# A transformer block on eight cores: new order of the self stage, PSUM banks in rotation, tail placed anew, key and query projection by row tiles

## Chip, cores and metric

The kernel runs on the 8 cores of one Trainium2 chip. Each core has two of the 16 batch rows and runs the same program; no core talks to another. The metric is the device time of the slowest core, in microseconds.

## What is computed

A block with self attention, cross attention to a context and a gated feed forward, each after a layer norm with gain and bias, each with a residual. x is (16, 112, 320), the context (16, 375, 192); there are 20 heads of 16 and the inner width of the feed forward is 1280. All is float32.

```python
h1 = _ln(x, n1_g, n1_b)
x = _attn(h1, h1, q1, k1, v1, o1_w, o1_b, heads) + x
h2 = _ln(x, n2_g, n2_b)
x = _attn(h2, context, q2, k2, v2, o2_w, o2_b, heads) + x
h3 = _ln(x, n3_g, n3_b)
proj = h3 @ ff_w1 + ff_b1
a, g = jnp.split(proj, 2, axis=-1)
ff = a * jax.nn.gelu(g, approximate=False) @ ff_w2 + ff_b2
return ff + x
```

_attn is softmax(q k^T / 4) v over the heads, then the output weights and bias.

## The kernel before

All is written out by hand: five instruction queues (SP for loads, TensorE, ScalarE, VectorE, GpSimd) run in the order of the code and wait for one another by semaphores. The names of the two batch rows of a core are member 0 and member 1.

PSUM has eight banks, b0 to b7; Sa is the pair b0 and b1, Sb the pair b2 and b3, Fa b4 and b5, Fb b6 and b7. Each piece of work that goes through PSUM is a use with a name. The table USES (line 54) lists them in TensorE's order: name, bank or pair, and the uses whose readers must have emptied the bank. claim (line 124) checks this order and issues those waits on TensorE; fill and empty count on two semaphores per bank. So the table says which reader TensorE waits for, and the four engine blocks at the end of the file (lines 500, 749, 941, 1049) say in which order each engine works. A wait on TensorE holds all that stands behind it in its queue.

**Start.** SP loads x, the identity, then the joined key and query weights wkq by columns (load_columns, line 228): the 448 first columns in two transfers (448 and 112 KB, first_keys_loaded), then the other 192 in two. TensorE runs bf16 warm-up products (keep_busy), turns the normalised x (norm_turn, uses n00 and n01), then project_keys_queries(i) (line 289) makes one block after the other, kq0 to kq4, each summing three row tiles of 128, 128 and 65 rows. Blocks 0 to 3 are 128 columns wide, block 4 is two products of 64 columns. VectorE copies keys and ScalarE queries out, masked by parity.

**Self stage.** Names by member b: v0, v1 values; ma, mc the products for the maxima of the scores and of the last group; tm0b the turn of the maxima, which ScalarE rounds (L720) and VectorE splits (L882) into a bias for the scores; sd, se the scores with this bias added by a product with row_of (L362, L365); ScalarE takes exponentials (L730); pd, pe probabilities times values (L407), with the sum of the row beside; ta, tb turns of heads (L435), VectorE divides (L889, L891); tc the return of heads (L445); o0b output product (L303), VectorE adds the residual (L903) and takes the statistics (L810 to L814); n1b turns the normalised rows. Context keys c (L311) and context values w (L303) of the cross stage do not depend on any of this and are put between as filling.

**Cross stage.** A cycle k is one group of four heads of a member, ten in all. For each head row r there is a product for the maxima (cross_max, L374, use x{k}r{r}, 32 rows by 375 columns) which VectorE reduces (L866) to one column; tm1k turns them (L347). cross_scores(k, half) (line 377) writes the scores of two rows (L386 bias, L393 scores) and carries the maxima of cycle k + 2 along: one ahead of the scores, one between the first and the second third. cross_values(k) is L421. In the cycles 2 to 9 of the maxima, rows 2 and 3 go to b4 and b5, and rows 0 and 1 to b4 and b5 behind them; b6 and b7 alternate between turns, values, queries and filling.

**Tail.** feed_up (L474, L482) makes the two halves of the up projection for one unit, ScalarE takes the gelu (L746), VectorE gates (L920), feed_down (L495) sums up in acc0 and acc1. Some units are done for member 0 alone while member 1 still turns heads, adds its residual and its norm (L820, L822, L830). GpSimd takes the power for the norm (L1042) and adds the last bias to x (L1047).

## Time and profile before

| | us |
|---|---|
| two timed runs | 141.01 and 145.11, median 143.06 |
| profiled execution | 139.6 |
| its span on the slowest core (core 2) | 137.8 |
| spans of all cores | 137.2 to 137.8 |
| TensorE matmuls busy | 128.0 |
| VectorE, ScalarE, GpSimd busy | 64.3, 43.7, 8.2 |

The profile is of one execution. The span is from the first to the last instruction of a core, and 1.8 us lie around it. Times in the rows are counted from the span's start. A float32 product is recorded as two matmuls, so the counts in the rows are twice those of the code where the data is float32. PE is TensorE, PEld its loads of weights, DVE VectorE, ACT ScalarE, POOL GpSimd. The name in brackets behind an idle time is what ended it. A row of the view by stretch has start and end, length, then for PE, PEld, DVE, ACT and POOL the busy time with the count in brackets, the granted TensorE clock as a share of 2.4 GHz, the busy share of the DMA engines and GB/s.

### The profile page before, as it was taken

The page shows a single profiled execution, that of the slowest core. Times are in us where ns is not written, and L with a number is a line of the kernel's source. Part 1 is how long each engine was busy: PE and PEld are TensorE (multiplying, and loading weights), DVE is VectorE, ACT ScalarE, POOL GpSimd, SP SyncE. Part 2 cuts the span into 40 slices and gives each one's busy share as a digit, 9 for nine tenths or more (in the row PEclk, how much of TensorE's full clock was granted, in tenths as well). Part 3 has the DMA queues.
Part 4 walks back from the last instruction along what each step waited for, and adds up shares of the span by engine and source line. Part 5 has one row for each costly group of instructions (what it writes and reads, how often), then busy time and mean ns, then how long its engine had stood idle before and what let it go on. Part 6 is the DMA issues. An engine that isn't in the chain of part 4 may idle for free.

```text
span 137.8 us, 3231 instructions; the slowest of 8 cores (137.2 to 137.8 us)
## 1 busy us (share of the span) xinstructions
PE 128.0 (93%) x1359; PEld 93.2 (68%) x1359; DVE 64.3 (47%) x176; ACT 43.7 (32%) x102; POOL 8.2 (6%) x19
## 2 busy tenths in 40 slices
PE   5989979899899999989999999999999799999991
PEld 2459545575575755568877777688887698788860
DVE  5852076107615448776477778572154612111111
ACT  4022610640153142256555555254420102210110
POOL 0650000000001000100000000040000300000000
DMA  4899999999930000000000000000000000001001
GB/s 109 162 297 226 256 286 421 259 225 195 296 114 0 0 0 5 0 0 7 0 0 5 0 5 0 5 0 5 0 0 7 0 0 0 0 0 46 0 0 42
DMA packets 5888, 10.24 MB, mean 74 GB/s; under 512 B 1132, under 2 KB 5170, under 8 KB 5490
## 3 DMA queue, kind: packets, MB, share of 16 engines
q1 hardware_dynamic: 5602, 9.88, 28.0%
q8 instruction: 11, 0.18, 0.6%
q10 hardware_dynamic: 272, 0.15, 0.4%
q14 instruction: 3, 0.02, 0.0%
HBM read 9.74 MB, written 0.29 MB: 73 GB/s over the span
## 4 chain that ended last, share of the span: by engine, by line
PE 78%; DVE 8%; DMA 5%; issue 2%; ACT 2%; SPq 1%; POOL 1%; DVEq 0%; POOLq 0%
PE ps L474 13%; PE ps L303 11%; PE ps L495 9%; PE ps L374 8%; PE ps L393 6%; PE ps L421 5%; DMA wkq_s<-in_wkq 5%; PE ps L295 4%; PE ps L482 4%; PE ps L311 4%; PE ps L460 3%; DVE mx L866 3%; PE ps L435 2%; PE ps L365 2%; DVE mx L854 2%
## 5 line engine op out<-in xcount | busy, mean ns | idle before, releaser
L730 ACT ACTIVATE probs<-ps 125x672 f32<-125x672 f32 (+2 forms) x28 | 19.3, 703 | 23.9 <-PE ps L393 18.8
L866 DVE TENSOR_REDUCE mx<-ps 112x1 f32<-112x375 f32 x40 | 19.9, 542 | 8.0 <-PE ps L374 7.9
L374 PE MATMUL ps<-k2T,q2T 32*112 32x375 f32 x80 | 20.1, 518 | 1.2 <-DVE mx L866 0.6
L474 PEld LDWEIGHTS ps<-hT,w_s 128*128 128x128 f32 x128 | 17.6, 192 | 1.5 <-issue 0.6
L474 PE MATMUL ps<-hT,w_s 128*128 128x112 f32 (+1 forms) x128 | 18.4, 296 | 0.0
L393 PE MATMUL ps<-q2T,k2T 32*125 32x112 f32 x240 | 16.6, 268 | 0.0
L393 PEld LDWEIGHTS ps<-q2T,k2T 32*125 32x125 f32 x240 | 15.8, 183 | 0.0
L920 DVE SCALAR_TENSOR_TENSOR uT<-ps,b_s,gl 128x112 f32<-128x112 f32 (+1 forms) x16 | 5.1, 357 | 18.9 <-ACT gl L746 18.9
L746 ACT ACTIVATE gl<-ps,b_s 128x112 f32<-128x112 f32 (+1 forms) x16 | 5.2, 374 | 27.3 <-PE ps L482 27.3
L495 PE MATMUL ps<-w_s,uT 128*112 128x320 f32 x40 | 12.4, 444 | 0.7 <-DVE uT L920 0.7
L374 PEld LDWEIGHTS ps<-k2T,q2T 32*112 32x112 f32 x80 | 7.8, 169 | 5.7 <-DVE mx L866 2.9
L495 PEld LDWEIGHTS ps<-w_s,uT 128*112 128x112 f32 x40 | 6.6, 176 | 4.1 <-DVE uT L920 0.9
L1042 POOL TENSOR_TENSOR rstd<-var_eps,neghalf 112x1 f32<-112x1 f32 x6 | 3.5, 577 | 99.1 <-DVE var_eps L814 99.1
L311 PE MATMUL ps<-ctxT,wkv_s 128*128 128x375 f32 (+1 forms) x24 | 8.8, 488 | 0.0
L303 PE MATMUL ps<-wkv_s,ctxT 128*125 128x320 f32 (+1 forms) x24 | 8.0, 454 | 0.0
L421 PE MATMUL ps<-probs,v_s 125*17 125x112 f32 x240 | 7.7, 261 | 0.2
L272 PE MATMUL ps<-warm 128*128 128x512 bf16 x16 | 6.5, 566 | 1.5 <-DVE warm L942 1.5
L847 DVE COPY v_s<-ps 125x320 f32<-125x320 f32 (+1 forms) x5 | 2.5, 490 | 10.1 <-PE ps L303 10.1
L386 PE MATMUL ps<-negmax,row_of 32*125 32x336 bf16 x40 | 7.1, 345 | 0.0
L421 PEld LDWEIGHTS ps<-probs,v_s 125*17 125x17 f32 x240 | 5.2, 97 | 2.4 <-issue 2.2
L295 PE MATMUL ps<-hT,wkq_s 128*128 128x224 f32 (+3 forms) x36 | 6.1, 358 | 0.7 <-DMA wkq_s<-in_wkq 0.7
L295 PEld LDWEIGHTS ps<-hT,wkq_s 128*128 128x128 f32 (+3 forms) x36 | 5.2, 172 | 1.6 <-DMA wkq_s<-in_wkq 1.2
(92 smaller groups left out, 158.9 us busy)
## 6 DMA issues: line engine op xcount, KB each, us to landing
w_s<-in_w SPq DMA_DIRECT2D x1, 2560.0 KB, 14.7
w_s<-in_w SPq DMA_DIRECT2D x1, 1600.0 KB, 23.6
w_s<-in_w SPq DMA_DIRECT2D x2, 640.0 KB, 19.2
wvo_s<-in_wvo SPq DMA_DIRECT2D x1, 640.0 KB
wqo_s<-in_wqo SPq DMA_DIRECT2D x2, 320.0 KB
wkq_s<-in_wkq SPq DMA_DIRECT2D x1, 448.0 KB, 5.2
ctxT<-in_ctx_t SPq DMA_DIRECT2D x2, 187.5 KB, 6.6
wkv_s<-in_wkv SPq DMA_DIRECT2D x1, 320.0 KB, 7.2
```

What stands on the lines that cost most here:

```text
L272: pe.matmul(ps[:, 5, 0:512], warm[:, 0:128], warm[:], start=True, stop=True)
L295: mm = pe.matmul(ps[p:p + m, psum.bank(use), 0:T], wkq_s[0:r, kt, c:c + m], hT[0:r, kt], start=kt == 0, stop=kt == KT - 1)
L303: mm = pe.matmul(ps[0:count, psum.bank(use), 0:D], xT[0:r, kt], w[0:r, kt, w0:w0 + D], start=kt == 0, stop=kt == len(rows) - 1)
L311: mm = pe.matmul(ps[:, psum.bank(use), 0:J], wkv_s[0:r, kt, 128 * m:128 * m + 128], ctxT[0:r, b, kt], start=kt == 0, stop=kt == 1)
L374: mm = pe.matmul(ps[0:N, psum.bank(use), 0:J], q2T[rows_of(r), b, g], k2T[rows_of(r), b, g // 2], start=True, stop=True)
L386: pe.matmul(ps[0:JW, r, 0:JT * N], row_of[rows_of(r), 0:1].broadcast_to([RG, JW]), negmax[rows_of(r), TURNS.index(f"tm1{k}")].unsqueeze(1) ...
L393: mm = pe.matmul(ps[0:JW, r, jt * N:jt * N + N], k2T[rows_of(r), b, g // 2, jt * JW:jt * JW + JW], q2T[rows_of(r), b, g], start=False, sto ...
L421: mm = pe.matmul(ps[RG * r:RG * r + VW, psum.bank(use), 0:N], v2s[:, b, jt, c], probs[0:JW, slot, r, jt * N:jt * N + N], start=jt == 0, st ...
L474: pe.matmul(ps[:, psum.bank(use) + half, j * w:j * w + w], w1_s[:, kt, half * F + 128 * (2 * i + j):half * F + 128 * (2 * i + j) + 128], h ...
L495: mm = pe.matmul(ps[0:N, psum.bank(use), 0:D], uT[:, b, i, j * N:j * N + N], w2_s[:, 2 * i + j], start=first and j == 0, stop=last and j == 1)
L730: psum.empty(act.activation(probs[0:keys, slot_of(name), 2 * half:2 * half + 2, 0:width], ps[0:keys, 2 * half:2 * half + 2, 0:width], ACT. ...
L866: psum.empty(dve.tensor_reduce(mx[:, maxima_of(f"tm1{k}"), r, 0:1], ps[0:N, psum.bank(use), 0:J], AX.X, ALU.max), use)
```

## The change

1. The weights wkq come as three transfers of whole row tiles, each with its own semaphore, instead of four by columns. The projection runs the row tile outermost and the five blocks inside, and starts a row tile once that tile's weights and its columns of both members (columns_ready) are there. Before, it began once all columns were there, and made one block after the other.
2. The self stage has another order on TensorE, VectorE and ScalarE: context keys 1 of member 0 ahead of mc, the values v1 ahead of se0, the transposes of the return of heads of member 1 ahead of the first cross maxima; on VectorE the residual and statistics of member 1 ahead of the cross maxima of cycle 1.
3. In the cross stage b4 to b7 are given out in rotation, to maxima, turns, values and filling alike, and x0 and x1 take banks of the self stage. Both maxima of a half stand ahead of its scores.
4. In the tail the up projection f02 stands around the output product o11 of member 1, ahead of the first down projection, and two down projections move. GpSimd's second bias addition waits until the last normalised rows are written.

The diff, cut to its core:

```diff
-    ("x4r0", "b4", "x4r2"), ("s2b", "Sb", "s1b"), ("x4r1", "b5", "x4r3"), ("pc1", "b7", "q1"), ("x5r2", "b4", "x4r0"),
+    ("x4r0", "b6", "q1"), ("x4r1", "b4", "x4r2"), ("s2b", "Sb", "s1b"), ("pc1", "b7", "x4r3"), ("x5r2", "b5", "tm13"),
...
-                load_columns(0, D + 128, first_keys_loaded)
-                load_columns(D + 128, 2 * D, wkq_loaded)
+                for kt, r in enumerate(ROWS):
+                    sp.dma_start(wkq_s[0:r, kt], wkq[128 * kt:128 * kt + r]).then_inc(wkq_loaded[kt], 16)
...
+                def project_keys_queries(blocks):
+
+                    for i in blocks:
+                        psum.claim(pe, f"kq{i}")
                     for kt, r in enumerate(BIASED):
+                        pe.wait_ge(wkq_loaded[kt], 16)
+                        for b in MEMBERS:
+                            if kt < KT - 1:
+                                pe.wait_ge(columns_ready[b], kt + 1)
+                            else:
+                                psum.wait_emptied(pe, f"n0{b}")
+                        for i in blocks:
+                            use = f"kq{i}"
+                            for p, c, m in KQ_BLOCKS[i]:
+                                mm = pe.matmul(ps[p:p + m, psum.bank(use), 0:T], wkq_s[0:r, kt, c:c + m], hT[0:r, kt],
+                                               start=kt == 0, stop=kt == KT - 1)
+                            if kt == KT - 1:
+                                psum.fill(mm, use)
...
-                    ahead = k + 2 < len(CROSS)
-                    if ahead:
+                    if k + 2 < len(CROSS):
                         cross_max(k + 2, 2 - 2 * half)
+                        cross_max(k + 2, 3 - 2 * half)
...
-                        if ahead and jt == 1:
-                            cross_max(k + 2, 3 - 2 * half)
...
                 heads_return(1, 1)
+                feed_up("f02", (0,))
+                project_out(1, 1)
+                feed_up("f02", (1,))
                 pe.wait_ge(w2_loaded, 32)
                 feed_down(0, 0, first=True)
-                project_out(1, 1)
+                norm_turn(2, 1)
                 feed_down(0, 1)
-                feed_up("f02")
-                norm_turn(2, 1)
-                feed_down(0, 2)
                 psum.wait_emptied(pe, "n21")
                 feed_up("fd3")
                 feed_up("fd4")
+                feed_down(0, 2)
                 feed_down(0, 3)
...
                 norm_rstd(2, 1)
+                pool.wait_ge(z_done, 3 * PB)
                 add_bias(1)
```

What the table and the code order make of TensorE's queue is shown for two places, and of VectorE's for one. First TensorE from the maxima of member 0 (L328) to their turn (L347), before; L311 are context keys, L340 the last maxima:

```order
L328 MATMUL ps<-k1T,q1T 112x112 [waits b2_emptied,b3_emptied,b1_emptied,b0_emptied]
L328 MATMUL ps<-k1T,q1T 112x112 x15
L311 MATMUL ps<-ctxT,wkv_s 128x375 [waits b6_emptied,wkv_loaded,ctx_loaded0]
L311 MATMUL ps<-ctxT,wkv_s 128x375
L340 MATMUL ps<-k1T,q1T 112x112 [waits Sb_emptied,Sa_emptied,b4_emptied]
L340 MATMUL ps<-k1T,q1T 112x112 x7
L311 MATMUL ps<-ctxT,wkv_s 128x375 [waits b7_emptied]
L311 MATMUL ps<-ctxT,wkv_s 128x375
L347 MATMUL ps<-eye,mx 128x112 [waits b4_emptied,doubled,maxima_cleared]
```

And with the change, where the same lines are L334, L317, L346 and L353:

```order
L334 MATMUL ps<-k1T,q1T 112x112 [waits b2_emptied,b3_emptied,b1_emptied,b0_emptied]
L334 MATMUL ps<-k1T,q1T 112x112 x15
L317 MATMUL ps<-ctxT,wkv_s 128x375 [waits b6_emptied,wkv_loaded,ctx_loaded0]
L317 MATMUL ps<-ctxT,wkv_s 128x375
L317 MATMUL ps<-ctxT,wkv_s 128x375 [waits b7_emptied]
L317 MATMUL ps<-ctxT,wkv_s 128x375
L346 MATMUL ps<-k1T,q1T 112x112 [waits Sb_emptied,Sa_emptied,b4_emptied]
L346 MATMUL ps<-k1T,q1T 112x112 x7
L317 MATMUL ps<-ctxT,wkv_s 128x375 [waits b5_emptied]
L317 MATMUL ps<-ctxT,wkv_s 128x375
L353 MATMUL ps<-eye,mx 128x112 [waits b4_emptied,doubled,maxima_cleared]
```

The second block of context keys, which waits for b7, has moved from behind the last maxima to ahead of them; the third stands behind them.

Next TensorE in half 1 of cross cycle 5 and the values behind it, before; L374 are maxima, L386 the bias, L393 the scores, L421 the values:

```order
L374 MATMUL ps<-k2T,q2T 112x375 [waits b4_emptied]
L386 MATMUL ps<-negmax,row_of 125x336 [waits b6_emptied,Sb_emptied]
L386 MATMUL ps<-negmax,row_of 125x336
L393 MATMUL ps<-q2T,k2T 125x112 x2
L374 MATMUL ps<-k2T,q2T 112x375 [waits b5_emptied]
L393 MATMUL ps<-q2T,k2T 125x112 x4
L421 MATMUL ps<-probs,v_s 17x112 [waits b7_emptied,Sb_emptied,Sa_emptied]
L421 MATMUL ps<-probs,v_s 17x112 x11
```

And with the change (L380, L392, L397, L425):

```order
L380 MATMUL ps<-k2T,q2T 112x375 [waits b7_emptied]
L380 MATMUL ps<-k2T,q2T 112x375 [waits b5_emptied]
L392 MATMUL ps<-negmax,row_of 125x336 [waits b5_emptied,Sb_emptied]
L392 MATMUL ps<-negmax,row_of 125x336
L397 MATMUL ps<-q2T,k2T 125x112 x6
L425 MATMUL ps<-probs,v_s 17x112 [waits b6_emptied,Sb_emptied,Sa_emptied]
L425 MATMUL ps<-probs,v_s 17x112 x11
```

The second maxima have moved from between the scores to ahead of them. They wait for the bank that the first maxima of this cycle's half 0 had, and the first ones for another bank.

Last VectorE from the copy of cycle 0's maxima (L876), before; L897 and L898 copy the returned heads, L866 reduces maxima, L882 splits a turn, L903 is the residual and L810 and L812 are the statistics:

```order
L876 COPY mx<-mx 112x4 [waits b4_emptied,b5_emptied,b3_emptied,b2_emptied]
L897 COPY onT<-ps 128x224 [waits b0_filled]
L898 COPY onT<-ps 64x112
L866 TENSOR_REDUCE mx<-ps 112x1 [waits b2_filled]
L882 SCALAR_TENSOR_TENSOR negmax<-rounded,masks,ps 128x112 [waits rounded_done]
L866 TENSOR_REDUCE mx<-ps 112x1 [waits b3_filled]
L866 TENSOR_REDUCE mx<-ps 112x1 [waits b4_filled]
L866 TENSOR_REDUCE mx<-ps 112x1 [waits b5_filled]
L876 COPY mx<-mx 112x4 [waits b4_emptied,b5_emptied,b3_emptied,b2_emptied]
L903 TENSOR_TENSOR x<-ps,x 112x320 [waits b7_filled]
L810 BN_STATS stats<-x 112x6 [waits b7_emptied]
L812 BN_AGGR mv<-stats 112x2 [waits stats_done]
```

And with the change (L877, L904, L809 to L813, L867, L883):

```order
L877 COPY mx<-mx 112x4 [waits b2_emptied,b3_emptied,b1_emptied,b0_emptied]
L904 TENSOR_TENSOR x<-ps,x 112x320 [waits b4_filled]
L809 BN_STATS stats<-x 112x6 [waits b4_emptied]
L811 BN_AGGR mv<-stats 112x2 [waits stats_done]
L813 TENSOR_SCALAR var_eps<-mv 112x1 [waits aggr_done]
L867 TENSOR_REDUCE mx<-ps 112x1 [waits b0_filled]
L883 SCALAR_TENSOR_TENSOR negmax<-rounded,masks,ps 128x112 [waits rounded_done]
L867 TENSOR_REDUCE mx<-ps 112x1 [waits b5_filled]
L867 TENSOR_REDUCE mx<-ps 112x1 [waits b6_filled]
L867 TENSOR_REDUCE mx<-ps 112x1 [waits b7_filled]
L877 COPY mx<-mx 112x4 [waits b6_emptied,b7_emptied,b5_emptied,b0_emptied]
```

The residual and the statistics of member 1 have moved from behind the reductions of cycle 1 to ahead of them and of the split of the first turn; the copies of the returned heads stand further ahead, before the reductions of cycle 0.

## Rows read from the trace of the kernel before

**Rows 1.** Busy time by stretch, self stage and entry into the cross stage.
```profile
15.16:49.70 34.54, 31.91 (x379) 21.00 (x377) 14.43 (x34) 11.53 (x26) 0.55 (x1) 1.00 0.73 195
49.70:66.37 16.67, 15.79 (x158) 10.75 (x157) 11.37 (x30) 6.06 (x15) 0.55 (x1) 1.00 0.01 2
```

**Rows 2.** Order of time, all engines, start to member 0's values: start, length, what, count.
```profile
7.43 1.03 PE L272 MATMUL ps<-warm 128*128 128x512 bf16 x4
...
7.71 0.99 DVE L830 TENSOR_SCALAR hT<-ps,lnc 128x112 f32<-128x112 f32 x3 [0.67 <-PE ps L280]
...
9.12 4.47 PEld L295 LDWEIGHTS ps<-hT,wkq_s 128*128 128x128 f32 x24 [1.16 <-DMA wkq_s<-in_wkq]
...
13.87 0.96 PEld L295 LDWEIGHTS ps<-hT,wkq_s 128*64 128x64 f32 x12 [0.28 <-issue]
...
15.16 1.87 PE L303 MATMUL ps<-wvo_s,hT 128*112 128x320 f32 x6
```

**Rows 3.** Order of time, TensorE, self stage.
```profile
20.35 0.66 PE L340 MATMUL ps<-k1T,q1T 32*112 32x112 f32 x16 [0.88 <-DVE mx L854]
...
27.51 0.26 PE L362 MATMUL ps<-negmax,row_of 32*112 32x112 bf16 x4 [0.59 <-issue]
...
31.09 1.34 PE L303 MATMUL ps<-wkv_s,ctxT 128*125 128x320 f32 x4
...
36.41 0.45 PE L445 MATMUL ps<-eye,on 112*128 112x112 f32 x3
37.55 0.26 PE L362 MATMUL ps<-negmax,row_of 32*112 32x112 bf16 x4 [0.69 <-DVE negmax L882]
```

**Rows 4.** Order of time, VectorE, maxima and divisions in the self stage.
```profile
31.20 2.09 DVE L854 TENSOR_REDUCE mx<-ps 112x8 f32<-112x896 f32 x2 [3.75 <-PE ps L328]
...
35.03 0.26 DVE L889 RECIPROCAL rsum<-ps 112x16 f32<-112x16 f32 x1
...
35.87 0.23 DVE L891 TENSOR_TENSOR on<-ps,rsum 112x64 f32<-112x64 f32 x1
```

**Rows 5.** The same view of VectorE, member 1's residual and statistics.
```profile
56.11 0.48 DVE L903 TENSOR_TENSOR x<-ps,x 112x320 f32<-112x320 f32 x1
...
57.37 0.15 DVE L814 TENSOR_SCALAR var_eps<-mv 112x1 f32<-112x1 f32 x1
```

**Rows 6.** Order of time, TensorE, queries of member 0 and cycle 0.
```profile
46.16 2.23 PE L460 MATMUL ps<-hT,wqo_s 128*128 128x112 f32 x18 [0.23 <-issue]
...
55.59 0.54 PE L374 MATMUL ps<-k2T,q2T 32*112 32x375 f32 x1
...
59.15 0.56 PE L374 MATMUL ps<-k2T,q2T 32*112 32x375 f32 x1 [0.63 <-DVE mx L866]
```

**Rows 7.** The same view of TensorE, cycle 3.
```profile
69.86 0.56 PE L374 MATMUL ps<-k2T,q2T 32*112 32x375 f32 x1
...
70.79 0.47 PE L347 MATMUL ps<-eye,mx 112*128 112x112 f32 x2
71.38 0.56 PE L374 MATMUL ps<-k2T,q2T 32*112 32x375 f32 x1
...
72.64 0.77 PE L421 MATMUL ps<-probs,v_s 125*17 125x112 f32 x24
73.34 0.56 PE L374 MATMUL ps<-k2T,q2T 32*112 32x375 f32 x1
```

**Rows 8.** Order of time, VectorE, first pair of reductions in cycle 3.
```profile
70.77 1.00 DVE L866 TENSOR_REDUCE mx<-ps 112x1 f32<-112x375 f32 x2 [0.70 <-PE ps L374]
```

**Rows 9.** Order of time, TensorE, VectorE and GpSimd, the tail around member 1's norm.
```profile
109.91 1.33 PE L495 MATMUL ps<-w_s,uT 128*112 128x320 f32 x4 [0.72 <-DVE uT L920]
...
107.39 0.84 DVE L820 TENSOR_SCALAR z<-x,mv,rstd 112x64 f32<-112x64 f32 x1 [0.66 <-POOL rstd L1042]
108.15 0.43 DVE L822 TENSOR_SCALAR z<-x,mv,rstd 112x320 f32<-112x320 f32 x1
...
107.32 0.86 POOL L1047 TENSOR_TENSOR x<-x,b_s 112x320 f32<-112x320 f32 x1
```

More of the change, by code:

```diff
@@ L287, in member @@
                     return hT[:, :, b * N:b * N + N]
-                def project_keys_queries(i):
-                    use = f"kq{i}"
-                    psum.claim(pe, use)
+                def project_keys_queries(blocks):
+                    for i in blocks:
+                        psum.claim(pe, f"kq{i}")
                     for kt, r in enumerate(BIASED):
-                        for p, c, m in KQ_BLOCKS[i]:
-                            mm = pe.matmul(ps[p:p + m, psum.bank(use), 0:T], wkq_s[0:r, kt, c:c + m], hT[0:r, kt],
-                                           start=kt == 0, stop=kt == KT - 1)
-                    psum.fill(mm, use)
+                        pe.wait_ge(wkq_loaded[kt], 16)
[11 more added lines that the diff above has]
+                                psum.fill(mm, use)
                 def tokens(use, xT, w, w0, rows, count):
@@ L510, in _ @@
                 pe.wait_ge(pv_cleared, 1)
-                for b in MEMBERS:
-                    psum.wait_emptied(pe, f"n0{b}")
-                for i in range(3):
-                    project_keys_queries(i)
-                pe.wait_ge(wkq_loaded, 32)
-                for i in range(3, 5):
-                    project_keys_queries(i)
+                project_keys_queries(range(5))
                 pe.wait_ge(wvo_loaded, 48)
@@ L831, in norm_columns @@
                                                 lnc[0:r, n, kt, 0:1], lnc[0:r, n, kt, 1:2], ALU.mult, ALU.add)
+                        if n == 0 and kt < KT - 1:
+                            ins.then_inc(columns_ready[b], 1)
                     psum.empty(ins, use)
```

61 lines of the change are left out of this document (30 added, 31 removed), and 52 rows, old and new, of the table USES.

## The prediction

> **What bounds the kernel now.** I read three views. First the busy time by stretch: TensorE has 31.91 us of matmuls in the 34.54 us of the self stage and 15.79 in the 16.67 of the entry into the cross stage, VectorE 14.43 and 11.37 [rows 1]. So TensorE's queue is the path, and an edit gains only what it takes out of TensorE's waits or lets run side by side there: 2.6 us in the one stretch, 0.9 in the other. The granted clock is 1.00 in both, so no term hangs on it. Second, TensorE's own order of time, which shows where these waits stand and what ended them, and how a cross cycle runs. Third, the same of VectorE and GpSimd, for what is late next. I number the ten cross cycles k = 0 to 9. A cycle is half 0 (score rows 0 and 1 of k, maxima rows 2 and 3 of k+2), the turn of the maxima of k+1, half 1 (scores 2 and 3, maxima 0 and 1), then the values of k-1.
>
> **A, the projection by row tiles: -0.3 us.** Before, the first pass starts at 9.12, released by the first 560 KB of weights. The last warm-up matmuls end at 8.46, and VectorE's columns are one record of three from 7.71 to 8.70, so that the first of them is there at about 8.1 [rows 2]. The new first transfer has 320 KB and stands at the same place of SP's queue: at the rate of the 560 KB it lands before 7, and the next two before TensorE comes to them, 2 and 4 us later. So TensorE begins at about 8.4, 0.7 earlier; the warm-up is late next. Against that stands the fifth block, two products 64 columns wide. The 24 wide passes take 13.87 - 9.12 = 4.75 us, 0.198 each; the six pairs of narrow ones take 15.16 - 13.87 = 1.29, where six wide ones would take 1.19 [rows 2]. So a visit to the narrow block costs at least 0.1, and there are three visits for one: +0.2. What the way in costs is hidden among the 24, and no more than 0.15. I count it like the way back, so +0.4, with +0.2 and +0.5 as ends. For A the ends are -0.8 and +0.2. The blocks' results now all come at the end. ScalarE's four query copies and the last heads then start some 0.3 us after the last fill as before, and the values of member 0 (1.8 us) still cover the copies. One DMA fewer stands ahead of the other loads on SP's queue; nothing waits for them.
>
> The Trainium skill (TensorEngine Tiling (Array Packing), Key Properties) speaks against this edit: a change of tiling mode drains the engine, so every one of the four further switches costs something and none can be hidden. By that rule the +0.4 stands; if products of both widths ran on without a drain, it would be 0 and A would be -0.7. The 0.1 over six wide passes is on the rule's side.
>
> **B, the new order of the self stage: -1.0 us.** TensorE stands 0.88 us ahead of the last maxima while VectorE reduces, 0.59 ahead of the second scores of member 0, and 0.69 ahead of the scores of member 1 [rows 3]. A second block of context keys (about 1.3 us) now lies in the first gap and the values of member 1 (1.8) in the second, both work that is done anyway: -1.5. The third gap moves. From the end of member 1's maxima, 31.09, to the return of heads at 36.41 TensorE had 5.3 us; without the 1.3 and 1.8 of values that now stand elsewhere it has 2.2 [rows 3]. In that time VectorE needs 2.09 for the maxima, 0.25 for the copy, and 35.03 to 36.10 for the divisions, 3.4 in all [rows 4]. So 1.1 us of new wait, which decides from the point where VectorE's 3.4 exceed the 2.2, takes the place of the 0.69. Together -1.1; I take -1.0, since ScalarE's copies now follow one another more closely. Ends: -1.6 (the new wait half as long) and -0.3 (one of the two covers fails).
>
> **C, the entry into the cross stage: +0.95 us.** From the first cross maxima at 49.70, the end of the first stretch [rows 1], to half 0 of k = 0 at 55.59 [rows 6] it took 5.9 us. Now VectorE's queue holds between them: the four reductions (from 0.9 after the maxima start, two in 1.00 [rows 8], so 1.9), the copy (0.25), member 1's residual and statistics, moved ahead of the split (56.11 to 57.52, 1.4 [rows 5]), one reduction, the split (0.4), two more reductions (1.0). 0.9 + 1.9 + 0.25 + 1.4 + 0.5 + 0.4 + 1.0 = 6.35. Half 0 waits for the last of these, since row 3 of k = 2 takes the bank of row 2 of k = 1, and all scores stand behind it. TensorE has about 5.2 us of work there, so the wait is some 1.1. The stretch is 0.5 longer, and 0.45 of transposes that stood in it are now ahead of it. Ends: +0.5 and +1.5.
>
> **D, cycles 0 and 1: -1.35 us.** From 55.59 to half 0 of k = 2 at 66.37 they take 10.8 us, with 0.63 of wait ahead of half 1 of k = 0 [rows 1, 6]. A half without waits is 70.79 - 69.86 = 0.93, values are 0.70, a turn is about 0.4 [rows 7], queries 2.2 [rows 6]. 4 x 0.93 + 2 x 0.4 + 0.7 + 2.2, and 1.3 for context keys and 0.45 for the norm's transposes, are 9.2; 0.25 more where TensorE still waits for a reduction or ScalarE's columns: 9.45. Ends: -1.8 and -0.6.
>
> **E, cycles 2 to 5: -1.35 us.** A cycle is 73.34 - 69.86 = 3.48 us. Half 1 starts at 71.38, 1.52 into it, because row 0's maxima take the bank of row 2's, whose reduction starts at 70.77 and is the first of two in 1.00. It lasts 72.64 - 71.38 = 1.26, because row 1 waits for the second [rows 7, 8]. With banks in rotation row 0 waits for nothing and row 1 for row 2's bank, the earlier of the two. Both now stand ahead of the scores, so half 1 still starts at 1.52, but lasts 0.93: 1.52 + 0.93 + 0.70 = 3.15, 0.33 less. With no wait at all it is 0.93 + 0.4 + 0.93 + 0.7 = 2.97; VectorE's work per cycle, four reductions, a split and a copy, some 2.5 us, fits either way. Four cycles: -1.35, ends -2.05 and -0.4.
>
> **F, cycles 6 and 7: +0.25 us.** Turns or returns of heads lie between the halves there, so row 0 has no wait before either; row 1 waits for the second reduction of the pair, about 2.0 into the cycle. That held a part of the scores and now holds all: some 0.12 each, ends 0 and +0.5.
>
> **G, the tail: -0.25 us.** TensorE waits 0.72 for a gate product at 109.91 [rows 9]. With the up projection placed ahead that gate is ready, and member 1's columns are late in its place. GpSimd's bias addition ran from 107.32 for 0.86; beside it VectorE's product of 64 columns took 0.84, the one of 320 behind it 0.43 [rows 9]. The added wait moves the addition behind both, so the normalised rows come about 0.6 earlier; without that cover G would be a loss of 0.3. I count the waits that remain at 0.35 and the split of the up projection at 0.1. Ends: -0.6 and +0.3.
>
> **Sum.** -0.3 - 1.0 + 0.95 - 1.35 - 1.35 + 0.25 - 0.25 = -3.05. The profiled execution took 139.6 us, a span of 137.8 and 1.8 around it, which gives 136.55. The two timed runs, 141.01 and 145.11 with the median 143.06, lie above it. From the middle between the profiled time and the lower of them, 140.3, the same change gives 137.3, and this is my number.
>
> **Rivals.** (1) What A and B bring is given back where VectorE sets the time, from 49.70 to 66.37, and C and D come out at nothing together with them; E, F and G are left: -1.35, so 138.25 on the profile's scale, 139.0 on mine. For it: C already eats most of A and B. Against: the stretched halves of k = 0 and 1 came from banks that are now apart. Chance 0.22. (2) TensorE is rid of nearly all its waits: cycles of 2.97, D at its end, C at +0.5, F at nothing. -0.3 - 1.0 + 0.5 - 1.8 - 2.05 - 0.25 = -4.9, so 135.4. For it: VectorE is idle for a quarter of a cycle. Against: the order has row 1 wait for row 2's bank. Chance 0.25. (3) Slower, lock step. A pair of reductions lasts 1.00, a half 0.93 [rows 7, 8]. Both maxima now stand ahead of the scores; if each pair has to wait for the reductions of the pair before, products and reductions alternate, 0.93 + 1.0 + 0.1 twice, a cycle of 4.05 and +0.57 over 3.48. In the six cycles from k = 2 that is +3.4 in place of E and F, in cycles 0 and 1 about -0.2 in place of D. With A, B, C and G: -0.6 - 0.2 + 3.4 = +2.6, so 142.9. It decides where both banks of a half come late, not one. Against it: the order has one such link in each half. Chance 0.08.
>
> **How the numbers follow.** The forecast has the other 0.45. A change of 2%, 2.8 us, is about what a measurement of this kernel can tell from none. Of the forecast's 0.45 some 0.3 lies beyond it, which with (2) makes 0.55; slower by over 2% is half of (3), 0.04; the rest, 0.41, lies within. The range 134.5 to 141.0 takes in (1) and (2) and the ends of the terms, and leaves most of (3) out.
>
> **What would show it.** A: the first projection pass at 8.3 to 8.6, the last done at about 14.8. B: no wait over 0.2 us ahead of the last maxima and of member 0's second scores, a new one of 0.7 or more ahead of the first return of heads. C: a wait of about 1.1 ahead of half 0 of k = 0. E: cycles of 3.15 with half 1 lasting 0.93. G: the product of 64 columns below 0.3. Cycles over 3.4, or no wait at C, would make the prediction wrong.

## The result, and the profile after

The changed kernel took 137.54 us in the median (136.55 to 156.99), the kernel before 142.52 (139.90 to 148.00) beside it; the ratio is 0.977, with a 95% interval of 0.970 to 0.983. Both medians are over all executions, while the ratio leaves out the slow ones, among them those in which the cores of a die show a lower granted clock. So the kernel is faster, clear of noise; whether by more than 2% is not settled. The number came out as forecast, 137.3. On the scale of the profiled execution 136.55 was forecast and 136.33 measured. The parts did not come out so: part B brought 1.6 us more than forecast where nothing disturbed it, and a stall that the prediction doesn't know took up to 1.0 of that back.

TensorE's queue still sets the end, so the starts of its own instructions divide the time up to TensorE's end without remainder; some 2.9 us of the span lie behind it in both kernels. Each row below is the difference of two starts in the view in order of time (the kernel before on core 2, the changed one on core 5, each the slowest of its execution, with spans of 137.8 and 134.5). The last column is a core of the same execution on which the self stage ran without a stop.

| stretch on TensorE | before | after, core 5 | after, core 4 |
|---|---|---|---|
| start to first projection pass | 9.12 | 8.37 | 8.15 |
| projection, to member 0's values | 6.04 | 6.69 | 6.65 |
| from there to the first cross maxima | 34.54 | 33.37 | 32.37 |
| to the bias of half 0 of k = 0 | 6.02 | 6.22 | 6.22 |
| to the same of k = 2 | 10.66 | 9.49 | 9.49 |
| to k = 6, four cycles | 13.94 | 13.00 | 13.00 |
| to k = 8, two cycles | 9.16 | 9.45 | 9.45 |
| to the first up projection | 5.94 | 5.94 | 5.95 |
| to TensorE's end | 39.46 | 39.12 | 39.12 |

From the first cross maxima on, all eight cores agree within 0.02 us in every stretch. They differ at the start, where the loads land at different times, and in the third row.

The projection of the changed kernel in order of time, PE being matmuls and PEld weight loads (start, length, engine, line, operation, tile, form, count):

```profile
8.37 6.76 PE L300 MATMUL ps<-hT,wkq_s 128*128 128x224 f32 x36
...
10.04 0.20 PEld L300 LDWEIGHTS ps<-hT,wkq_s 128*64 128x64 f32 x4 [0.28 <-issue]
10.57 1.43 PEld L300 LDWEIGHTS ps<-hT,wkq_s 128*128 128x128 f32 x8 [0.33 <-issue]
...
15.06 1.87 PE L309 MATMUL ps<-wvo_s,hT 128*112 128x320 f32 x6
```

The first pass is 0.75 earlier than in [rows 2], but these are two different cores. Over all eight, the first pass starts at 8.35 in the mean against 8.88, and from there to member 0's values it takes 6.66 against 6.03. The weight loads show the three visits to the narrow block: 0.28 of idle on the way in and 0.33 on the way out, where before there was one visit (four records are two products, one for each half of the narrow block).

The busy time by stretch, first core 5, then core 4 (stretch, length, busy of TensorE, its weight loads, VectorE, ScalarE, GpSimd, granted clock, DMA share, GB/s):

```profile
15.06:48.43 33.37, 31.96 (x381) 21.62 (x379) 14.30 (x34) 11.95 (x29) 0.56 (x1) 1.00 0.78 203
48.43:64.14 15.71, 15.01 (x157) 10.46 (x156) 11.37 (x30) 5.88 (x15) 0.55 (x1) 1.00 0.01 3
```

```profile
14.79:47.16 32.37, 31.52 (x381) 21.37 (x379) 14.30 (x34) 11.83 (x29) 0.55 (x1) 1.00 0.72 207
```

Against [rows 1] the idle time in the self stage fell from 2.63 to 0.85 on core 4. Core 5 lost a whole microsecond again, and the order of time shows where:

```profile
33.34 0.47 PE L353 MATMUL ps<-eye,mx 112*128 112x112 f32 x2 [0.17 <-DVE mx L877]
...
34.35 0.48 PE L449 MATMUL ps<-eye,on 112*128 112x112 f32 x3 [0.54 <-DVE on L892]
...
36.83 0.41 PE L371 MATMUL ps<-q1T,k1T 32*112 32x112 f32 x6
37.80 0.44 PE L371 MATMUL ps<-q1T,k1T 32*112 32x112 f32 x2 [0.56 <-issue]
38.17 1.87 PE L309 MATMUL ps<-wvo_s,onT 128*112 128x320 f32 x6
```

The same place on core 4, in the same view:

```profile
36.56 0.41 PE L371 MATMUL ps<-q1T,k1T 32*112 32x112 f32 x8
36.90 1.87 PE L309 MATMUL ps<-wvo_s,onT 128*112 128x320 f32 x6
```

Of the three waits of [rows 3] none is left, and the predicted new one (0.17 and 0.54 on VectorE) is small. But on core 5 the last group of score products is torn in two: from its start to the output product it takes 1.34 us instead of 0.34. The profile names nothing that TensorE waited for; the row says issue. I call such a stop a stall. It is the same group of products on every core that stops, and what it costs is 1.0 us on core 5, 0.7 on 0 and 1, some 0.5 on 3, 6 and 7, none on 2 and 4. In the profile of before no core stops there.

Cycle 2 of the changed kernel in order of time, first on TensorE:

```profile
64.13 0.57 PE L380 MATMUL ps<-k2T,q2T 32*112 32x375 f32 x2
...
65.07 0.47 PE L353 MATMUL ps<-eye,mx 112*128 112x112 f32 x2
65.47 0.74 PE L380 MATMUL ps<-k2T,q2T 32*112 32x375 f32 x2
65.76 0.35 PE L392 MATMUL ps<-negmax,row_of 32*125 32x336 bf16 x2
...
66.68 0.77 PE L425 MATMUL ps<-probs,v_s 125*17 125x112 f32 x24
67.38 0.57 PE L380 MATMUL ps<-k2T,q2T 32*112 32x375 f32 x2
```

And VectorE's first pair of reductions in it:

```profile
65.05 1.00 DVE L867 TENSOR_REDUCE mx<-ps 112x1 f32<-112x375 f32 x2 [1.86 <-PE ps L380]
```

A cycle is 67.38 - 64.13 = 3.25 us, against 3.48 in [rows 7]. Row 0 starts at once at 65.47; row 1 needs the bank that the first of the two reductions frees at about 65.6, and the bias stands behind it at 65.76, 1.63 into the cycle.

The tail in order of time, VectorE and GpSimd around member 1's norm:

```profile
104.34 0.31 DVE L819 TENSOR_SCALAR z<-x,mv,rstd 112x64 f32<-112x64 f32 x1 [0.66 <-POOL rstd L1043]
104.57 0.44 DVE L821 TENSOR_SCALAR z<-x,mv,rstd 112x320 f32<-112x320 f32 x1
...
105.09 0.86 POOL L1048 TENSOR_TENSOR x<-x,b_s 112x320 f32<-112x320 f32 x1 [0.79 <-DVE z L821]
```

The product of 64 columns takes 0.31 instead of 0.84 [rows 9], and the bias addition stands behind both.

### The profile page after: what moved, and what is told of

It is laid out like the page before. It is cut to its first block, busy times and chain, and to the rows that moved or that the text cites. A ratio compares the mean times of both kernels' runs of the same rounds, so it can differ in the third digit from the quotient of the medians.

```text
span 134.5 us, 3233 instructions; the slowest of 8 cores (133.3 to 134.5 us)
## 1 busy us (share of the span) xinstructions
PE 127.8 (95%) x1359; PEld 94.0 (70%) x1359; DVE 63.3 (47%) x176; ACT 43.9 (33%) x102; POOL 8.2 (6%) x19
## 4 chain that ended last, share of the span: by engine, by line
PE 49%; issue 38%; DVE 7%; DMA 2%; POOL 2%; DVEq 0%; POOLq 0%
PE ps L478 9%; PE ps L309 8%; PE ps L499 8%; PE ps L300 5%; PE ps L317 4%; PE ps L486 3%; DMA x<-in_x 2%; PE ps L371 2%; DVE mx L855 2%; PE ps L411 2%; PE ps L277 2%; PE ps L464 1%; PE ps L334 1%; DVE mx L867 1%; POOL rstd L1043 1%
## 5 line engine op out<-in xcount | busy, mean ns | idle before, releaser
L867 DVE TENSOR_REDUCE mx<-ps 112x1 f32<-112x375 f32 x40 | 19.9, 540 | 6.7 <-PE ps L380 6.6
L380 PE MATMUL ps<-k2T,q2T 32*112 32x375 f32 x80 | 17.6, 518 | 0.5 <-DVE mx L867 0.5
L397 PE MATMUL ps<-q2T,k2T 32*125 32x112 f32 x240 | 16.3, 265 | 0.0
L397 PEld LDWEIGHTS ps<-q2T,k2T 32*125 32x125 f32 x240 | 15.5, 183 | 0.0
L380 PEld LDWEIGHTS ps<-k2T,q2T 32*112 32x112 f32 x80 | 6.4, 169 | 4.3 <-issue 3.6
L317 PE MATMUL ps<-ctxT,wkv_s 128*128 128x375 f32 (+1 forms) x24 | 8.6, 488 | 0.0
L425 PE MATMUL ps<-probs,v_s 125*17 125x112 f32 x240 | 7.7, 261 | 0.0
L392 PE MATMUL ps<-negmax,row_of 32*125 32x336 bf16 x40 | 7.1, 344 | 0.0
L300 PE MATMUL ps<-hT,wkq_s 128*128 128x224 f32 (+3 forms) x36 | 6.8, 369 | 0.0
L486 PE MATMUL ps<-hT,w_s 64*128 64x112 f32 (+1 forms) x64 | 6.3, 314 | 0.0
L353 PE MATMUL ps<-eye,mx 112*128 112x112 f32 x24 | 5.6, 317 | 0.5 <-DVE mx L877 0.2
```

Of the source, the lines that this page charges most:

```text
L300: mm = pe.matmul(ps[p:p + m, psum.bank(use), 0:T], wkq_s[0:r, kt, c:c + m], hT[0:r, kt], start=kt == 0, stop=kt == KT - 1)
L317: mm = pe.matmul(ps[:, psum.bank(use), 0:J], wkv_s[0:r, kt, 128 * m:128 * m + 128], ctxT[0:r, b, kt], start=kt == 0, stop=kt == 1)
L380: mm = pe.matmul(ps[0:N, psum.bank(use), 0:J], q2T[rows_of(r), b, g], k2T[rows_of(r), b, g // 2], start=True, stop=True)
L392: pe.matmul(ps[0:JW, r, 0:JT * N], row_of[rows_of(r), 0:1].broadcast_to([RG, JW]), negmax[rows_of(r), TURNS.index(f"tm1{k}")].unsqueeze(1) ...
L397: mm = pe.matmul(ps[0:JW, r, jt * N:jt * N + N], k2T[rows_of(r), b, g // 2, jt * JW:jt * JW + JW], q2T[rows_of(r), b, g], start=False, sto ...
L425: mm = pe.matmul(ps[RG * r:RG * r + VW, psum.bank(use), 0:N], v2s[:, b, jt, c], probs[0:JW, slot, r, jt * N:jt * N + N], start=jt == 0, st ...
```

## The experiments

All are edits of the changed kernel, but one, which edits the kernel before. Stretches are those of the table. The experiments with fixed banks, with the statistics back and with neighbours apart were executed once each and have no ratio; they are read by their stretches.

**Second maxima between the scores.** Banks stay in rotation; rows of the table of uses are swapped to match.

```diff
                         cross_max(k + 2, 2 - 2 * half)
-                        cross_max(k + 2, 3 - 2 * half)
...
                     for jt in range(JT):
+                        if jt == 1 and k + 2 < len(CROSS):
+                            cross_max(k + 2, 3 - 2 * half)
```

> The changed kernel with the second maxima of each half between the scores again (banks stay in rotation). Theory (the order, not the banks, holds half 1): row 1's wait for row 2's reduction, 0.2 us in each half 1 of the changed kernel, now lies behind the bias and the first scores, and row 0 has no wait, so a cycle goes from 3.25 to 3.0 us, 1.0 us over cycles 2 to 5, and the span from 134.5 to about 133.3; ratio to the kernel before about 0.969. Rival (maxima between the scores hold the scores up, as in the kernel before, where half 1 lasted 1.26): half 1 lasts 1.1 or more, cycles of 3.25 or longer, span 134.5 or above, ratio 0.977 or above.

Measured: the four cycles take 12.12 instead of 13.00, and the rest of the cross stage another 0.5 less (5.88, 9.60 and 9.16 for 6.22, 9.49 and 9.45). One cycle of this kernel on TensorE, in order of time, core 4:

```profile
66.73 0.47 PE L348 MATMUL ps<-eye,mx 112*128 112x112 f32 x2
67.14 0.56 PE L375 MATMUL ps<-k2T,q2T 32*112 32x375 f32 x1
67.14 0.35 PE L386 MATMUL ps<-negmax,row_of 32*125 32x336 bf16 x2
...
68.13 0.77 PE L421 MATMUL ps<-probs,v_s 125*17 125x112 f32 x24
68.83 0.56 PE L375 MATMUL ps<-k2T,q2T 32*112 32x375 f32 x1
```

The bias now starts 0.41 behind the turn instead of 0.69, and the cycle is 3.03. The theory holds for the stretches. The ratio, 0.979 (0.974 to 0.984) where 0.969 was expected, doesn't show it: five cores have spans of 132.0 to 132.8, but the slowest core of each run lies 2 to 4 us above them. One (135.0) has a stall of 1.57 us in the self stage, another (134.8) began its projection at 10.38, when its weights had landed.

**Narrow block once, at the end.**

```diff
-                project_keys_queries(range(5))
+                project_keys_queries(range(4))
+                project_keys_queries([4])
```

> The changed kernel with the four wide blocks by row tiles first, and the narrow block's three pairs together at the end. Theory (each visit to the 64-wide block costs TensorE a fixed 0.25 to 0.3 us over its passes): two visits fewer, the projection lasts 6.1 to 6.2 us instead of 6.69, span 134.0, ratio about 0.973. Rival (the projection is long because TensorE waits between row tiles for weights or columns): it still lasts 6.6 to 6.7, with the waits seen between row tiles; ratio 0.977.

The weight loads of this kernel in order of time, core 5:

```profile
8.29 4.46 PEld L300 LDWEIGHTS ps<-hT,wkq_s 128*128 128x128 f32 x24 [0.28 <-issue]
...
13.03 0.96 PEld L300 LDWEIGHTS ps<-hT,wkq_s 128*64 128x64 f32 x12 [0.28 <-issue]
14.32 1.35 PEld L309 LDWEIGHTS ps<-wvo_s,hT 128*112 128x112 f32 x6 [0.33 <-issue]
```

The projection takes 5.95 to 5.97 on seven cores (6.34 on one that waited for weights): 0.70 less for two visits, more than the 0.5 to 0.6 of the theory. But the ratio came out worse, 0.986 (0.982 to 0.991). The profiled execution is the slowest of six, 143.13 us where the fastest took 137.54, with spans of 133.8 to 141.3. Core 5 in order of time, at the same group of products as above:

```profile
36.09 0.41 PE L371 MATMUL ps<-q1T,k1T 32*112 32x112 f32 x4
38.71 0.72 PE L371 MATMUL ps<-q1T,k1T 32*112 32x112 f32 x4 [2.21 <-issue]
39.36 3.54 PE L309 MATMUL ps<-wvo_s,onT 128*112 128x320 f32 x6
```

And its busy time by stretch around it:

```profile
36.00:39.00 3.00, 0.79 (x19) 0.61 (x16) 0.00 (x0) 0.92 (x1) 0.00 (x0) 0.83 1.06 346
39.00:50.00 11.00, 11.00 (x76) 7.33 (x74) 3.57 (x11) 2.21 (x5) 0.55 (x1) 0.50 0.14 43
```

The stall has grown to 2.2 us; behind it the granted clock is 0.50, 1.2 GHz, in the whole of the 11 us shown, and the six records of the output product take 3.54 instead of 1.87. All eight cores stop, here or in a group of member 0's first values at about 29 us. On core 5 TensorE comes to the place 0.7 earlier than in the changed kernel, and stands there 1.65 longer. The DMA view of this core from 36 to 38 us, by queue (packets, MB, share of 16 engines):

```profile
q1 hardware_dynamic: 508, 0.65, 102.0%
q8 instruction: 1, 0.02, 3.9%
```

In these 2 us one packet of 0.02 MB of instructions is on its way among 508 packets of weights. That made the next theory.

**Loads of w1 and w2 held back** until the cross maxima.

```diff
+                sp.dma_start(b1_rows[:], b1.rearrange("o (t p) -> (o t) p", p=128)).then_inc(b1_loaded, 16)
+                psum.wait_filled(sp, "x0r0")
                 load_tiles(w1_s, w1, D, w1_loaded)
...
```

> The changed kernel with the loads of w1 and w2 (and b2) held on SP's queue until the first cross maxima are done, at about 48 us; the small load of b1 goes ahead of them. In the changed kernel TensorE stands still in the self stage at one of two fixed instructions, with nothing to wait for (issue): among the second scores of member 1 at about 37.5 us on cores 0, 1 and 5 of the profiled run, 0.3 to 0.6 us, and in other runs up to 3.4, there or among the first values at about 29, with a lower granted clock behind the long ones. From the first scores of member 0 to the queries it takes 19.47 us on cores without a stall and 19.9 to 20.5 on the others. Theory (TensorE's next block of instructions is fetched behind the weights' packets, which keep the DMA engines busy until about 40 us): without these loads there is no stall in the self stage on any core, 19.47 on all, no core at a lower clock; median span of undisturbed cores 133.8 instead of 134.2, and the slowest core of a run within 1 us of it; ratio to the kernel before 0.968. Rival 1 (the stall has another cause): it stands where it stood. Rival 2 (the fetch is as late wherever the loads run): the stalls of 0.3 us or more move into the cross stage, and the ratio stays 0.977.

Measured from the first scores of member 0 to the queries: 19.47 us on all eight cores, no stall left in the self stage. And rival 2 is true as well: three cores keep 13.00 for the four cycles, the other five lose 0.9 to 1.7 there, where the loads now run. The busy time by stretch on core 7:

```profile
70.00:72.00 2.00, 1.45 (x29) 1.09 (x28) 1.68 (x5) 1.12 (x3) 0.00 (x0) 1.00 1.05 361
72.00:74.00 2.00, 1.18 (x29) 0.99 (x30) 0.00 (x0) 0.25 (x1) 0.00 (x0) 1.00 0.96 309
```

The stall in order of time, in the middle of a group of cross values:

```profile
72.82 0.57 PE L426 MATMUL ps<-probs,v_s 125*17 125x112 f32 x13 [1.37 <-issue]
```

There is no ratio for this run. Its median is 139.68 against 140.96 beside it, and its profiled spans are 133.1 to 137.2, so nothing is gained over the changed kernel. The stall goes where the loads go, and only there.

**Loads paced**: 17 pieces of 320 KB, each behind a bank's fill. The diff shows the first eight; the rest of w1 and w2 follow in the same way.

```diff
+                gates = iter(['ma0b', 'c02', 'w00', 'w01', 'ma1b', 'c10', 'w02', 'w10', 'n10', 'w11', 'x0r3', 'x1r3', 's0b', 's1b', 's2b', 's3b', 's4b'])
+                for kt in range(2):
+                    for c in range(0, 2 * F, 640):
+                        psum.wait_filled(sp, next(gates))
+                        sp.dma_start(w1_s[:, kt, c:c + 640], w1[128 * kt:128 * kt + 128, c:c + 640]).then_inc(w1_loaded, 16)
...
```

> The changed kernel with the loads of w1 and w2 cut into 17 pieces of 320 KB, each issued only when TensorE has filled a given bank, one about every 2 to 4 us from 18 to 72 us, so that the DMA engines are free for about half of that time. Theory (the stalls are fetches of instructions behind a full DMA queue; holding the loads back only moved them): no issue stall over 0.1 us in the self stage (19.47 from first scores to queries on all cores) nor in the cross stage (9.49 and 13.00), no core at a lower clock for a stall; spans 133 to 134.3 on all cores, so the slowest of a run falls by about 1 us against the changed kernel; ratio to the kernel before 0.965 to 0.972. Rival (a stall of this kind comes with any load in flight, or with the two fixed blocks whatever the queues do): stalls of 0.3 us or more on several cores, in the self stage, the cross stage or both, ratio 0.975 or more.

Ratio 0.966 (0.963 to 0.968), six runs from 135.49 to 135.78, spans 133.1 to 134.0, 19.47 or 19.48 from the first scores to the queries on all cores. The busy time from 36 to 40 us on core 5, of the changed kernel:

```profile
36.00:40.00 4.00, 3.44 (x55) 2.60 (x52) 0.45 (x1) 1.83 (x2) 0.00 (x0) 1.00 0.95 302
```

And of this one:

```profile
36.00:40.00 4.00, 4.00 (x62) 2.74 (x58) 1.31 (x4) 1.73 (x2) 0.00 (x0) 1.00 0.32 86
```

With the DMA engines a third busy instead of 95%, TensorE loses nothing.

The DMA view also has the packets of instructions themselves. Narrowed to 1 us, it gives for the second one of a core, in this order, the paced kernel (core 5, 29 to 30 us), the kernel before (core 2, 34 to 35), the changed kernel on a core without a stall (core 4, 33.5 to 34.5) and on core 5 (35 to 36), and the narrow-block run (core 5, 36 to 37):

```profile
q8 instruction: 1, 0.02, 6.8%
q8 instruction: 1, 0.02, 8.0%
q8 instruction: 1, 0.02, 6.6%
q8 instruction: 1, 0.02, 7.9%
q8 instruction: 1, 0.02, 7.7%
```

Narrowed further, it gives when each starts. Beside it stands when TensorE is at the last group of member 1's first scores:

| kernel, core | instruction packet starts | TensorE there |
|---|---|---|
| paced, 5 | 29.80 | 36.66, no stall |
| before, 2 | 34.08 | 38.49, no stall |
| changed, 4 | 34.00 | 36.56, no stall |
| changed, 5 | 35.21 | stands, goes on at 37.80 |
| narrow block once, 5 | 36.13 | stands, goes on at 38.71 |

With the loads as they were this packet starts at 33.5 to 35.2 us on the 16 cores of the kernel before and the changed one; with paced loads it starts at 29.2 to 30.1. The runs of this document have 66 stalls with over 0.2 us of idle time, and all end 2.4 to 3.1 us after the start of a packet of instructions, but one at 3.5. So the stall is a wait for instructions, and what makes them late is the traffic of the weights. When TensorE's sequencer asked for them isn't shown.

**The kernel before with paced loads**: the same edit, with gates at like places of its own order. This one edits the kernel before.

> The kernel before with its loads of w1 and w2 paced in the same way. Theory (the stall is a cost that the change brought on itself: with it TensorE comes to the second scores of member 1 at 35.6 to 36.9 us instead of 37.6 to 38.9, ahead of its fetch): the kernel before gains next to nothing, spans stay at 137.0 to 138.0, ratio 0.996 to 1.002; 21.90 us from the first scores to the queries on all cores. Rival (pacing is worth the same 1.1% to any of these kernels, so that the whole step from 0.977 to 0.966 is no part of the change's account): ratio 0.985 to 0.992.

Ratio 1.000 (0.997 to 1.003), 21.90 on all cores. So the stall is a cost that the change brought on itself, about 1.1% of the time (0.977 against 0.966). The packet was late in the kernel before too, but TensorE came to the products later still.

**All three together**: the diffs of the first, second and fourth experiment.

> Three edits together: second maxima between the scores, narrow block once at the end, loads of w1 and w2 paced. Theory (they add up once the fetches have free DMA engines): 5.95 for the projection, 19.47 in the self stage, 5.88, 9.60, 12.12 and 9.16 in the cross stage as each had alone, spans of 131.0 to 131.8 on all cores, ratio 0.950 to 0.955. Rival (an earlier TensorE meets the next late thing): spans above 132.5 on some cores in each run, ratio 0.960 or more.

Ratio 0.952 (0.949 to 0.954), median 133.60, six runs from 133.41 to 133.91, spans 130.9 to 131.8. The stretches are those that each edit had alone: 5.95 to 6.00, 19.47, 5.88, 9.60, 12.12, 9.16. This version beats both kernels. The same three with loads only held, not paced (the diff of the third instead of the fourth), did not:

> The changed kernel with three edits together: second maxima between the scores, narrow block once at the end of the projection, loads of w1 and w2 held. Theory: the three add up, since each lies on TensorE's path in another stretch: projection 5.95 instead of 6.65, self stage without a stall (19.47), from the first cross maxima to half 0 of k = 8 32.8 instead of 38.2 less 1.4, so spans of 131.2 to 131.8 on all cores and a ratio of about 0.952. Rival (an earlier TensorE meets the next late thing, a load or a fetch of instructions, as the narrow-block experiment did, where spans rose to 134 to 141): spans above 133, ratio 0.965 or more.

Its ratio is 0.989 (0.984 to 0.994). Six cores have spans of 132.9 to 133.8 in the profiled run, the others 136.0 and 139.1, with stalls of 1.70 and 2.61 us in the cross stage. The rival was right there.

**Fixed banks**, with both maxima ahead: from k = 2 on the table gives the banks of the kernel before. Two uses of it:

```diff
-    ("x4r0", "b6", "q1"), ("x4r1", "b4", "x4r2"),
+    ("x4r0", "b4", "x4r2"), ("x4r1", "b5", "x4r3"),
```

> The changed kernel with the banks of the cross stage as before from k = 2 on (rows 2 and 0 of the maxima on b4, rows 3 and 1 on b5, the rest on b6 and b7), but both maxima of a half still ahead of its scores. Theory (the rotation is what makes the new order bearable: each half now waits for both reductions of the half before, lock step): cycles 2 to 5 last 3.7 to 4.1 us, with waits of 0.4 us or more ahead of both halves. Rival (the banks matter little): cycles stay at 3.25 to 3.5.

Cycle 2 on TensorE in order of time, core 0; its half 0 starts at 63.06:

```profile
64.00 0.47 PE L348 MATMUL ps<-eye,mx 112*128 112x112 f32 x2
64.58 1.02 PE L375 MATMUL ps<-k2T,q2T 32*112 32x375 f32 x3
65.14 0.35 PE L387 MATMUL ps<-negmax,row_of 32*125 32x336 bf16 x2
...
66.76 0.57 PE L375 MATMUL ps<-k2T,q2T 32*112 32x375 f32 x2
```

Four cycles take 14.82, 3.70 each, at the lower end. Only half 1 is late: its bias is at 2.08 into the cycle, behind the second reduction; half 0 isn't, so the lock step of both halves that was expected did not come. With the kernel before, the changed one and the first experiment this fills a square: fixed banks 3.48 with the second maxima between the scores and 3.70 with both ahead; rotation 3.03 and 3.25. Rotation is worth 0.45 a cycle, and placing both maxima ahead costs 0.22 either way.

**Statistics of member 1 back** behind the reductions of k = 1.

```diff
                 double_cross_maxima(0)
-                add_residual(0, 1)
-                norm_stats(1, 1)
...
                 double_cross_maxima(1)
+                add_residual(0, 1)
+                norm_stats(1, 1)
                 norm_scale(1, 1)
```

> The changed kernel with member 1's residual and statistics back behind VectorE's reductions of k = 1 (the turn of k = 0 gets b3, so that it doesn't wait for the residual). Theory (they are what makes half 0 of k = 0 wait 0.55, and only their place changes): from the first cross maxima to half 0 of k = 0 5.7 us instead of 6.22, and from there to half 0 of k = 2 9.8 to 10.1 instead of 9.49, since the reductions of k = 2 now stand behind them; together within 0.2 of 15.71. Rival (the entry is held by TensorE's own work or by the reductions alone): the first stretch stays within 0.1 of 6.22. Other rival (they are covered in the new place): the first shrinks by 0.5 and the second stays, a gain of 0.5.

The first stretch is 5.67 instead of 6.22 and the second 10.91 instead of 9.49: a loss of 0.87 in all, where at most 0.2 was expected. On core 1 VectorE goes through residual, statistics and scaling in one piece there, from 54.20 until its next reductions at 56.64, 0.66 of it a wait for GpSimd. In order of time, TensorE's second maxima of half 1 are late:

```profile
57.24 1.02 PE L375 MATMUL ps<-k2T,q2T 32*112 32x375 f32 x3 [0.68 <-DVE mx L862]
```

The place that the change gave them is the cheaper one. From the first cross maxima to half 0 of k = 2 the whole change gained 0.97 (15.71 against 16.68), so this one move is most of it.

**The old projection and its loads.**

```diff
-                for kt, r in enumerate(ROWS):
-                    sp.dma_start(wkq_s[0:r, kt], wkq[128 * kt:128 * kt + r]).then_inc(wkq_loaded[kt], 16)
+                for i, (c0, c1) in enumerate(((0, D + 128), (D + 128, 2 * D))):
+                    sp.dma_start(wkq_s[:, 0:2, c0:c1], wkq[0:256, c0:c1].rearrange("(k p) m -> p k m", p=128)).then_inc(wkq_loaded[i], 16)
+                    sp.dma_start(wkq_s[0:64, 2, c0:c1], wkq[256:D, c0:c1]).then_inc(wkq_loaded[i], 16)
...
```

> The changed kernel with the projection and its loads as before (four transfers by columns, one block after the other). Theory (part A is worth 0.1 us: 0.75 of start gained, 0.65 of passes lost): first pass at about 9.1, projection 6.04 long, span 134.6, ratio 0.978. Rival (part A is worth the predicted 0.3 or more, since an early start also helps what follows): span 134.8 or more, ratio 0.979 or more. Other rival (part A costs time): span 134.2 or less.

Inconclusive as a whole. The projection takes 6.01 to 6.07, as before. But the first pass is at 8.99 to 10.12 in this execution and at 8.55 to 9.16 in the kernel before, with the same loads, so the landing of the first weights varies by more than A is worth. Ratio 0.980 (0.974 to 0.986).

**No wait ahead of the bias addition.**

```diff
-                pool.wait_ge(z_done, 3 * PB)
                 add_bias(1)
```

> The changed kernel without GpSimd's wait ahead of its second bias addition. Theory (the addition beside VectorE's 64-column product stretches both): that product takes 0.8 us or more instead of 0.31, member 1's transposes and columns come about 0.5 later, and the tail is 0.3 to 0.5 longer, span 134.9, ratio 0.980. Rival (the up and down projections placed ahead cover it): the product is stretched, but no wait of TensorE grows by over 0.1 and span and ratio stay, 134.5 and 0.977.

GpSimd and VectorE in order of time, core 1:

```profile
103.83 0.86 POOL L1048 TENSOR_TENSOR x<-x,b_s 112x320 f32<-112x320 f32 x1
103.90 0.84 DVE L819 TENSOR_SCALAR z<-x,mv,rstd 112x64 f32<-112x64 f32 x1 [0.66 <-POOL rstd L1043]
```

The tail takes 39.64 instead of 39.12, within 0.02 on all eight cores. The theory holds, at 0.52. The ratio, 0.986 (0.978 to 0.994), is worse than this accounts for: in the profiled execution TensorE stood 3.40 us on one core and 1.66 on another in the self stage, which the edit doesn't touch.

**Neighbours set apart** ahead of the queries.

```diff
                 self_values("sd1", 1, range(4))
+                norm_turn(1, 0)
                 self_values("se1", 1, [4])
-                norm_turn(1, 0)
                 psum.wait_emptied(pe, "pd1")
                 heads_turn(0, 1, 0)
+                context_values(1, 1)
                 psum.wait_emptied(pe, "pe1")
                 heads_turn(0, 1, 1)
-                context_values(1, 1)
```

> The changed kernel with three neighbours on TensorE set apart ahead of member 0's queries: the norm's transposes between member 1's two lots of values, and the context values w11 between the transposes of its heads, as it was before. Theory (part B gave 1.5 us more than the waits account for because work of one shape now stands together, and each further change of shape or tile costs TensorE about 0.1): from the first scores of member 0 to the queries 0.2 to 0.4 us more than 19.47 on cores without an issue stall, with no new wait on another engine. Rival (the surplus comes from the smaller waits alone): 19.47 within 0.05, or more only by a wait that the trace shows.

From the first scores to the queries core 5, with a stall of the 0.7 kind, takes 20.65, so 0.45 more than the 20.20 of the changed kernel's cores with that stall. But 0.29 of it is a wait that I hadn't seen, the norm's rows not yet being scaled, as the order of time shows:

```profile
41.87 0.51 PE L272 MATMUL ps<-eye,z 112*128 112x112 f32 x3 [0.29 <-DVE z L816]
```

That leaves 0.16 for three changes of neighbour, half of the 0.1 each that the theory wants. Which pairs cost what isn't settled by it.

## Why the number was right and its parts were not

| term | predicted | after, core 5 |
|---|---|---|
| A projection | -0.3 | -0.1 |
| B self stage | -1.0 | -1.6, and -2.6 without the stall |
| C entry | +0.95 | +0.6 |
| D cycles 0 and 1 | -1.35 | -1.2 |
| E cycles 2 to 5 | -1.35 | -0.95 |
| F cycles 6 and 7 | +0.25 | +0.3 |
| G tail | -0.25 | -0.35 |

For B and C the 0.4 of transposes that moved from the one stretch to the other are counted as there. The terms come to -3.05 and -3.3.

**A** was mis-sized in the visits to the narrow block: 0.35 each on the path, not 0.2, as the second experiment shows, so the passes ended at 15.06 and not at about 14.8. The start came as worked out, at 8.37. But the 0.7 that it was to gain was read from core 2 of the kernel before, one of the two on which the first pass came latest; over the eight cores the start gained 0.53 and the passes lost 0.63, so that A brought nothing, or cost 0.1.

**B** was wrong twice. The covers worked, and the new wait ahead of the return of heads was 0.71 in two parts instead of 1.1; the 0.23 ahead of the queries [rows 6] went too, which I hadn't counted. That makes -1.7. The rest of the 2.6, some 0.9, is the same work in less time, and 0.55 of it can be named: the five lots of context values took 6.35 us from start to next start, waits left out, and take 5.80, 1.18 a lot ahead of score or output products where it was 1.27 ahead of the small products of values. That different neighbours cause it was only argued; the experiment that set three apart found half of what it should. So this part of B stays open. And nothing in the prediction has TensorE stop without a wait: the stall of 0.5 to 1.0 us on six of eight cores is the step that was missing. Its cause is shown by four runs: it goes when the loads go, it appears where they are put, it is gone on all cores when they are thinned out, and thinning them out gives the kernel before nothing. What it waits for is shown by the packets of instructions, 2.4 to 3.1 us ahead of its end.

**C** and **D** have the right mechanism; the wait at half 0 of k = 0 was 0.55, half of the 1.1. Moving the statistics ahead turned out to be a gain of 0.87, not merely a change of place. Rival 1, by which all that A and B gain is given back up to half 0 of k = 2, is out: TensorE gets there at 64.14 on core 5, 2.2 us earlier than before.

**E** missed in one step: "half 1 still starts at 1.52". Row 1 starts at 1.52, but the bias and the scores stand behind it and start at 1.63, so a cycle is 3.25 instead of 3.15. Rival 2 with its 2.97 described another order: with the second maxima between the scores the cycle is 3.03. Rival 3, the lock step, would have needed the fixed banks, and even with them was 3.70 and not 4.05.

**F** and **G** hold; the cover of G, the late bias addition, is worth 0.52 against the 0.6 predicted, and the product of 64 columns takes 0.31 where the prediction wanted it below 0.3.

So the total was near because an underestimate of 1.6 in B met an unforeseen stall of up to 1.0, smaller overestimates of the gain in A, D and E, and a cost in C that came out 0.35 lower. That these cancel is luck.

## What to carry to other kernels

When waits are taken out of a queue that sets the end, compare the profiled cores with each other, not only before with after: here most stretches agree to 0.02 us on all cores, and the one that doesn't is where time is lost. An issue gap at the same instruction on several cores, beside a DMA share near 1.0, was instructions arriving late; look for their packet in the DMA view, and spread the loads that aren't needed soon over the time until they are. And where a wait may stand ahead of independent work, put some of that work first: the second maxima behind the first scores cost nothing, ahead of them 0.22 us a cycle.

## What was new of the hardware

Instructions are loads too. The page of the changed kernel counts 11 packets on queue 8 over the span, 0.18 MB, so 16 KB each. The Trainium skill (Runtime: NRT & Kernel Launch, Instruction fetch mechanics) says that an engine's sequencer fetches blocks of 16 KiB by its own DMA queue and that crossing a boundary is "mostly hidden". The size agrees. Hidden it was in the kernel before and with paced loads; in the other runs, with the DMA engines kept busy by the weights, TensorE stood for up to 3.4 us at a time.

A stall can cost twice, once as idle time and once by the clock behind it. Of the twelve longest in these profiles, 1.56 to 3.40 us, ten were followed by a granted clock of 0.50, and two, of 1.56 and 1.76, were not. On one core it fell to 0.50 without a stall ahead: core 3 of the run with the statistics back, at about 59 us, for some 7 us. On core 5 of the narrow-block run the first scores to the queries took 27.95 us instead of 19.47, of which the wait shown is only 2.21.
